# Self and cross attention of a decoder as one sequence of sixteen tiles, with two norms ahead and the causal gathers between the roots

## What was changed

The self and cross calls become one call of sixteen tiles: tile 8 is cross tile 0, and reads x of tile 0 once its self residual is added. Weights of a part are waited for at its first tile. In the prologue of every call both first norms and their transposes come ahead of the first projection. The cross normalisation of the sums has three small steps instead of five. In the causal block GpSimd gathers tile 1 ahead of everything else, and tile n + 2 behind the root of tile n; before it gathered tiles 1 and 2 ahead of the first root and tile n + 3 behind the root of tile n.

```diff
-def attention16(nc, C, tag, kind, w, ahead=None, slots=None, split=None):
-
-    cross, causal, biased = kind == "cross", kind == "causal", kind == "self"
+def attention16(nc, C, tag, segments, ahead=None, slots=None, split=None):
+
+
+    TILES = NT * len(segments)
+    CROSS = NT * [k for k, _ in segments].index("cross") if segments[-1][0] == "cross" else TILES
+    causal, biased = segments[0][0] == "causal", segments[0][0] == "self"
...
+        def of(n, name):
+            return segments[n // NT][1][name]
+
+        def crossed(n):
+            return n >= CROSS
...
+            if slots:
+                slots.fetch(pool, 1)
             pool.memset(V2[:, :, :, :, :], 0.0).then_inc(zeroed, 1)
...
                 pool.wait_ge(zeroed, 3)
-                for n in range(1, NROWS):
-                    slots.fetch(pool, n)
                 for n in range(NT):
                     root(n)
-                    if n + NROWS < NT:
-                        slots.fetch(pool, n + NROWS)
+                    if n + 2 < NT:
+                        slots.fetch(pool, n + 2)
                         if n < 4:
                             slots.rope.product(pool, (2, 3, 6, 7)[n])
                 for i in (0, 1, 4, 5):
                     slots.rope.product(pool, i)
-            elif biased:
-                for n in range(NT):
+            else:
+                for n in range(2):
                     root(n)
+                    wait_loaded(pool, n)
                     shift(n)
-            else:
-                root(0)
-                root(1)
-                shift(0)
-                shift(1)
-                for n in range(NT):
-                    if n + 2 < NT:
+                for n in range(TILES):
+                    if n + 2 < TILES:
                         root(n + 2)
+                        wait_loaded(pool, n + 2)
                         shift(n + 2)
-                    split.low(pool, n)
-                    if n >= 1:
+                    if crossed(n):
+                        split.low(pool, n - CROSS)
+                    if crossed(n - 1):
                         droot(n - 1)
-                droot(NT - 1)
+                droot(TILES - 1)
...
             turn(0)
+            turn(1)
             qk(0)
             values(0)
-            turn(1)
             scores(0)
...
                 u, sums = n % 2, O[:, :, HD]
+                before = n + 2 * max(n - CROSS, 0)
                 dve.wait_ge(o_ok, n + 1)
-                steps = 5 if cross else 1
+                if crossed(n):
+
+                    dve.tensor_copy(rs[:, 1, :], sums).then_inc(r_step, 1)
+                    dve.wait_ge(r_step, before + 1)
+                    dve.scalar_tensor_tensor(rs[:, 2, :], rs[:, 1, :], 1e-8, rs[:, 1, :], ALU.mult, ALU.add).then_inc(r_step, 1)
+                    dve.wait_ge(r_step, before + 2)
+                    before += 2
+                    sums = rs[:, 2, :]
                 dve.reciprocal(rs[:, 0, :], sums).then_inc(r_step, 1)
-                dve.wait_ge(r_step, n * steps + 1)
-                if cross:
-
-                    dve.tensor_tensor(rs[:, 1, :], sums, rs[:, 0, :], ALU.mult).then_inc(r_step, 1)
-                    dve.wait_ge(r_step, n * steps + 2)
-                    dve.tensor_scalar(rs[:, 1, :], rs[:, 1, :], 1e-8, None, ALU.add).then_inc(r_step, 1)
-                    dve.wait_ge(r_step, n * steps + 3)
-                    dve.reciprocal(rs[:, 2, :], rs[:, 1, :]).then_inc(r_step, 1)
-                    dve.wait_ge(r_step, n * steps + 4)
-                    dve.tensor_tensor(rs[:, 0, :], rs[:, 0, :], rs[:, 2, :], ALU.mult).then_inc(r_step, 1)
-                    dve.wait_ge(r_step, n * steps + 5)
+                dve.wait_ge(r_step, before + 1)
                 dve.tensor_tensor(cn[:, u, :].rearrange("p (h d) -> p h d", d=HD), O[:, :, 0:HD], bcast(rs[:, 0, :], 2, HD),
...
             norm_a(0)
             norm_b(0)
+            norm_a(1)
+            norm_b(1)
             k_mask(0)
             v_copy(0)
-            norm_a(1)
-            norm_b(1)
             soft(0)
...
+                    if n + 1 == CROSS:
+                        dve.tensor_scalar(rsbo[:, :], of(n + 1, "bo")[:, :], C["rs"][:, 0:1], None, ALU.mult).then_inc(ready, 1)
+                        dve.wait_ge(ready, 1)
...
-            w_c0["count"] += 16
...
+        w_c0["count"] += 16
         with first.stack:
-            attention16(nc, C, "a0", "self", w_a0, ahead=ahead)
-            attention16(nc, C, "c0", "cross", w_c0, split=split)
+            attention16(nc, C, "a0", (("self", w_a0), ("cross", w_c0)), ahead=ahead, split=split)
         rows = SlotRows(g, C, RopeTables(g, a, split.raw))
         C["rope"] = rows.rope
         moe_slots(nc, C, a, rows)
-        attention16(nc, C, "a1", "causal", w_a1, slots=rows)
+        attention16(nc, C, "a1", (("causal", w_a1),), slots=rows)
         attention128(nc, C, w_x)
```

More of the change, by code:

```diff
@@ L102, in attention16 @@
         sb, ps = m.sb, m.ps
-        wq, wk, wv, wo, loaded, nload = (w[k] for k in ("wq", "wk", "wv", "wo", "loaded", "count"))
-        bq, bk = w.get("bq"), w.get("bk")
-        bv, bo, gamma, beta = (w.get(k) for k in ("bv", "bo", "gamma", "beta"))
+        def of(n, name):
+            return segments[n // NT][1][name]
+        def crossed(n):
+            return n >= CROSS
         st = sb(f"{tag}st", [P, 2, 6])
@@ L119, in attention16 @@
             cmask16 = sb(f"{tag}cmask16", [P, HG, S], BF16)
-        if cross:
+        if CROSS < TILES:
             dl = sb(f"{tag}dl", [P, 2, D])
@@ L124, in attention16 @@
             dmv = sb(f"{tag}dmv", [P, 2, 4])
-        else:
-            mx = sb(f"{tag}mx", [P, H])
-            nb = sb(f"{tag}nb", [P, H])
-            PT = sb(f"{tag}PT", [P, 2, NP, P])
+        mx = sb(f"{tag}mx", [P, H])
+        nb = sb(f"{tag}nb", [P, H])
+        PT = sb(f"{tag}PT", [P, 2, NP, P])
         p_q = ps(f"{tag}pq", [P, 512])
@@ L156, in pair_of, with wait_loaded @@
             return 4 * g + 2 * r + i
+        def wait_loaded(eng, n):
+            if n % NT == 0:
+                w = segments[n // NT][1]
+                eng.wait_ge(w["loaded"], w["count"])
         @block.gpsimd
         def _(pool):
+            if slots:
+                slots.fetch(pool, 1)
             pool.memset(V2[:, :, :, :, :], 0.0).then_inc(zeroed, 1)
@@ L173, in shift @@
                 pool.wait_ge(hn_ok, n + 1)
-                pool.tensor_tensor(x[:, n, :], x[:, n, :], (beta if cross else bo)[:, :], ALU.add).then_inc(xb_ok, 1)
+                pool.tensor_tensor(x[:, n % NT, :], x[:, n % NT, :], of(n, "beta" if crossed(n) else "bo")[:, :], ALU.add).then_inc(xb_ok, 1)
             def droot(n):
-                u = n % 2
-                pool.wait_ge(dvar_ok, n + 1)
+                u, i = n % 2, n - CROSS
+                pool.wait_ge(dvar_ok, i + 1)
                 pool.tensor_tensor(dmv[:, u, 3:4], dmv[:, u, 2:3], neghalf[:, 0:1], ALU.pow).then_inc(drstd_ok, 1)
-                pool.wait_ge(drstd_ok, n + 1)
+                pool.wait_ge(drstd_ok, i + 1)
                 pool.wait_ge(xb_ok, n + 1)
-                xt, d = x[:, n, :], dl[:, u, :]
+                xt, d = x[:, i, :], dl[:, u, :]
                 for k, (dst_, src, other, op) in enumerate((
                         (d, d, dmv[:, u, 0:1].to_broadcast([P, D]), ALU.subtract), (d, d, dmv[:, u, 3:4].to_broadcast([P, D]), ALU.mult),
-                        (d, d, gamma[:, :], ALU.mult), (xt, xt, d, ALU.add))):
+                        (d, d, of(n, "gamma")[:, :], ALU.mult), (xt, xt, d, ALU.add))):
                     pool.tensor_tensor(dst_, src, other, op).then_inc(pool_step, 1)
-                    pool.wait_ge(pool_step, n * 4 + k + 1)
+                    pool.wait_ge(pool_step, i * 4 + k + 1)
             if slots:
                 pool.wait_ge(zeroed, 3)
-                for n in range(1, NROWS):
-                    slots.fetch(pool, n)
                 for n in range(NT):
                     root(n)
-                    if n + NROWS < NT:
-                        slots.fetch(pool, n + NROWS)
+                    if n + 2 < NT:
+                        slots.fetch(pool, n + 2)
                         if n < 4:
@@ L232, in q_copy @@
                     for g in range(DC):
-                        ins = act.activation(qT[:, u, g, :], p_qg[:, g, :], ACT.Identity, bias=(bk if cross else bq)[:, g:g + 1])
+                        bias = of(n, "bk" if crossed(n) else "bq")
+                        ins = act.activation(qT[:, u, g, :], p_qg[:, g, :], ACT.Identity, bias=bias[:, g:g + 1])
                     ins.then_inc(q_out, 1)
@@ L252, in ct_copy @@
                 act.activation(cT[:, n % 2, :, :], p_o[:, 0:D].rearrange("p (c t) -> p c t", c=DC), ACT.Copy).then_inc(ct_out, 1)
-            act.wait_ge(loaded, nload)
+            wait_loaded(act, 0)
             h_out(0)
+            h_out(1)
             q_copy(0)
[L257 to L260, removed]
```

(119 more changed lines are left out.)

## The program it belongs to

```python
x = x + self_attn(layernorm(x))           # 16 heads of 16, biases
x = x + cross_attn(layernorm(x), ctx)     # 16 heads of 16, clipped scores, mask, layernorm of the delta
x = x + moe(layernorm(x))                 # 32 experts, top 4, capacity 256, and a shared one
x = x + causal_attn(layernorm(x))         # 16 heads of 16
x = x + grouped_attn(layernorm(x), ctx)   # 16 query heads of 128, 4 key heads, rotary
x = x + moe_dense(layernorm(x))           # 64 experts and a shared one

def cross_attn(hs, at):
    q, k, v = heads(hs @ Wq.T + bq), heads(at @ Wk.T + bk), heads(at @ Wv.T + bv)
    scores = clip(where(attend, clip(q @ k.T / 4, -50, 50), -10000), -50, 50)
    probs = softmax(scores)
    probs = probs / (probs.sum(-1) + 1e-8)
    delta = rs * ((probs @ v) @ Wo.T + bo)
    return (delta - mean(delta)) / sqrt(var(delta) + 1e-5) * gamma + beta
```

## The kernel as it stood

| what | value |
|---|---|
| median of three runs | 1099.77 us (1099.46 to 1103.67) |
| the profiled execution's own time | 1104.6 us |
| its span | 1102.8 us |
| PE busy | 845.6 us, 77% of the span |
| DVE busy | 722.0 us, 65% |
| ACT busy | 486.8 us, 44% |
| POOL busy | 384.1 us, 35% |
| mean granted clock of TensorE | 0.893 |

### Profiler output for the unedited kernel

How to read it: one execution, slowest core, us unless ns; L and a number is a source line. 1 busy time by engine, 2 the same in 40 slices (tenths; PEclk the granted TensorE clock), 3 DMA queues, 4 the chain that set the end, 5 groups by cost and what they waited for, 6 DMA issues and landing times. The chain is left out here.

```text
span 1102.8 us, 17200 instructions
## 1 busy us (share of the span) xinstructions
PE 845.6 (77%) x5527; PEld 555.5 (50%) x5534; DVE 722.0 (65%) x1519; ACT 486.8 (44%) x1241; POOL 384.1 (35%) x348
## 2 busy tenths in 40 slices
PE   3995884343877716886788899888747999999997
PEld 2774663221666514663466667666633444444443
DVE  2772795654899916864778887776264655665565
ACT  0762441311555414552456555555343445454543
POOL 1110475366455465331544444343011121212120
PEclk9995897556999958996899999999857999999999
DMA  9900000222788621100000000000015443434441
GB/s 319 400 1 1 1 2 3 61 79 88 245 280 270 221 69 46 40 1 0 1 1 1 1 0 0 0 1 1 1 46 135 113 130 103 133 103 130 112 107 39
DMA packets 49346, 90.64 MB, mean 82 GB/s; under 512 B 7046, under 2 KB 30089, under 8 KB 48778
## 3 DMA queue, kind: packets, MB, share of 16 engines
q1 hardware_dynamic: 46218, 81.63, 23.8%
q0 software_dynamic: 3072, 8.30, 2.4%
HBM read 67.71 MB, written 22.29 MB: 82 GB/s over the span
## 5 line engine op out<-in xcount | busy, mean ns | idle before, releaser
L1182 POOL TENSOR_TENSOR m1ws<-m1raw,m1ws 128x768 f16<-128x768 f32 x33 | 55.0, 1668 | 219.1 <-ACT m1raw L1185 219.1
L716 POOL TENSOR_TENSOR xqr<-xqr,xt 128x512 f32<-128x512 f32 x48 | 61.2, 1275 | 140.0 <-DVE xt L1052 140.0
L1492 DVE TENSOR_TENSOR m1sg<-m1sg,m1Wb 128x512 f32<-128x512 f32 x66 | 62.2, 943 | 62.5 <-ACT m1sg L1410 52.0
L1452 PE MATMUL m1pg<-m1hs,m1ws 128*128 128x512 f16 x396 | 97.5, 383 | 3.9 <-PEq L58 3.9
L1463 PE MATMUL m1py<-m1ap,m1ws 128*128 128x512 f16 x396 | 96.3, 379 | 1.4 <-DVE m1ap L1504 1.4
L1452 PE MATMUL m1pu<-m1hs,m1ws 128*128 128x512 f16 x396 | 96.8, 381 | 0.0
L1414 ACT ACTIVATE m1ap<-m1ac 128x512 f16<-128x512 f32 x66 | 41.6, 630 | 117.2 <-DVE m1ac L1498 117.2
L1504 DVE TENSOR_TENSOR m1ap<-m1ac,m1ap 128x512 f16<-128x512 f32 x66 | 45.7, 692 | 45.9 <-ACT m1ap L1414 45.9
L1452 PEld LDWEIGHTS m1pg<-m1hs,m1ws 128*128 128x128 f16 x396 | 38.9, 98 | 51.4 <-issue 5.4
L1463 PEld LDWEIGHTS m1py<-m1ap,m1ws 128*128 128x128 f16 x396 | 38.6, 98 | 48.6 <-DVE m1ap L1504 2.3
L1452 PEld LDWEIGHTS m1pu<-m1hs,m1ws 128*128 128x128 f16 x396 | 39.0, 98 | 47.5 <-issue 1.4
(11 more groups left out here) (315 smaller groups left out, 2056.5 us busy)
## 6 DMA issues: line engine op xcount, KB each, us to landing
m1Wb<-wt_dram SPq DMA_DIRECT2D x66, 256.0 KB, 3.9
m1raw<-in_m_w SPq DMA_DIRECT2D x33, 384.0 KB, 4.2
slots_in<-zeros SPq DMA_DIRECT2D x1, 8192.0 KB, 26.7
m0rg<-in_m_wgu SPq DMA_DIRECT2D x32, 256.0 KB, 3.7
m0xg<-slots_in SPq DMA_DIRECT2D x32, 256.0 KB, 3.7
slots_out<-m0yo SPq DMA_DIRECT2D x32, 256.0 KB, 2.8
m0rd<-in_m_wd SPq DMA_DIRECT2D x32, 128.0 KB, 3.1
xwo<-in_x_wo SPq DMA_DIRECT2D x1, 2048.0 KB, 18.6
```

The source lines that it names most:

```text
L716: pool.tensor_tensor(blk, blk, t2[:, k % 2, :, :], ALU.add).then_inc(add_ok, 1)
L1182: pool.tensor_tensor(ws[:, u, 1, :], raw[:, u, :], ws[:, u, 0, :], ALU.subtract).then_inc(prep_ok, 1)
L1452: ins = pe.matmul(bank[:, :], part(ws, u, sw, c, which), hs[:, sh, c, CH * q:CH * q + CH], start=(k == 0), stop=(k == 5))
L1492: dve.tensor_tensor(sg[:, q, :], sg[:, q, :], Wb[:, u, CH * q:CH * q + CH], ALU.mult).then_inc(sw_ok, 1)
```

## Forecast, written ahead of the run

It took the blocks' meeting to be all on the path, because the expert stage begins only when x is complete. Terms: -23 - 4.5 - 1 + 3 = -25.5 us; 1099.8 - 25.5 = 1074 us, range 1066 to 1081 us.

## Timing with the edit

The edit saved 2.9% of the run time.

The changed kernel took 1069.5 us (median, 1067.61 to 1070.7) where the kernel before took 1101.15 us on the same chips (1099.46 to 1103.67): 31.65 us less, a ratio of 0.9709 with a 95% interval of 0.9689 to 0.9728.

What follows compares the result with a forecast made beforehand.

Steps and rivals of the forecast that it cites:

- The meeting of the blocks: Self tile 5 to cross tile 0: 48.2 us should become about 25.3 us as one sequence, so some 23 us go.
- The shorter normalisation of the cross sums: Cross tiles: two of five dependent steps go, about 0.55 us in each of 8 tiles, 4.5 us gained.
- The 0.37 us: Cross normalisation: the cost read for one dependent small step that goes; 0.6 us a tile estimated with the waits between.
- the 0.55 us forecast: Cross normalisation: the part of 0.6 us a tile that counts, since TensorE waits 1.07 us per tile for this chain.
- Both first norms ahead in the self block: Self block: removes a TensorE wait before the first scores but delays the first projection; 1 us gained.
- The causal block: Causal block, gathers reordered and second root behind a train: 3 us lost, between 3 us gained and 7 us lost.
- the price of a train of gathers: Causal loop: a tile with four gathers behind its root takes 10.34 us, without 8.08 us; one more tile pays 2.3 us.

## Looking back

### Why the prediction was right

The main cause of the 31.65 us is that the self block no longer runs dry before the cross block fills. With self and cross attention put back as two calls, and everything else as changed, the kernel took 1087.63 us instead of 1069.5 us: 18.1 us. Between the products of probabilities by values of self tile 5 and cross tile 0 the traces show 48.2 us before, 42.5 us with two calls, 22.6 us as one sequence. The time, 1069.5 us, lies in the predicted 1066 to 1081 us and 4.5 us under the predicted 1074 us; but of the four terms only the first was right: the second was too large, the third too small, and the fourth had the wrong sign.

That the time still fell into the range is in part luck. The prediction put at nothing a move of ScalarE's work that the change also makes and that costs 9.0 us: with that work put back where it was, the kernel took 1060.52 us, below the range. This loss hid that the other terms gave more than was forecast.

**The meeting of the blocks: 23 us forecast.** 25.5 us in the traces. 19.9 us of it (42.5 - 22.6) are the single sequence. The other 5.7 us came with the shorter filling of the cross block, as the kernel with two calls already has it: there TensorE waits 1.1 us for the second norm, where before it waited 3.67 us for it ahead of the first scores:

```profile
112.47 0.69 PE L281 MATMUL c0pv<-ident,c0hn 128*128 128x128 f32 x2 [3.67 <-DVE c0hn L405]
```

That speaks for the reordered norms and not for the later split, behind whose first part ScalarE before still waited 1.54 us for VectorE; but no run tried the two apart.

**The shorter normalisation of the cross sums: 4.5 us forecast.** This step failed. It priced the small steps by their mean durations and took them to be free of other engines. The 0.37 us that it read for one of them was already a step held up by GpSimd: before, the step took 0.18 us in the first cross tile, with GpSimd idle, and 0.37 us in a steady one, where it ended with GpSimd's work on the cross delta (VectorE, then GpSimd):

```profile
124.55 0.18 DVE L461 TENSOR_TENSOR c0rs<-c0rs 128x16 f32<-128x16 f32 x1
...
132.82 0.37 DVE L461 TENSOR_TENSOR c0rs<-c0rs 128x16 f32<-128x16 f32 x1
```

```profile
131.85 1.30 POOL L186 TENSOR_TENSOR c0dl<-c0dl,c0dmv 128x256 f32<-128x256 f32 x2
```

A steady cross tile went from 8.44 us to 8.68 us instead of falling. The prediction overlooked that the change also puts ScalarE's part of the weight split behind the tile's own exponential instead of a tile ahead. GpSimd's subtraction of 1.65 us then starts just as VectorE comes to its small step, which reads two operands from SBUF, and that step takes 1.28 us (median of eight tiles) instead of 0.17 us, ending 0.02 us after the subtraction. With ScalarE's part alone moved back a tile earlier the step took 0.176 us, a tile 7.42 us and the kernel 1060.52 us, 9.0 us less. With the five steps put back in the changed kernel, it took 1071.54 us: the shortening earns 2.0 us as the change stands, at the edge of the spread. With the split in its old place the three steps make the tile 8.44 - 7.42 = 1.0 us shorter than the five did before, which is more than the 0.55 us forecast; this rests on two traces, and no run had five steps and the old split in one sequence. The Trainium skill, "SBUF — State Buffer", section "SBUF: two separate sides", says that VectorE and GpSimd share a pair of ports which whichever starts first keeps for its whole instruction, where VectorE's instruction has two SBUF inputs and GpSimd's reads SBUF, or where VectorE's runs in a 2-port performance mode. The traces agree: 1.28 us against 0.17 us for the step with two SBUF inputs, while the statistics, with one SBUF input, took their usual 0.42 us from 121.09 us on, inside GpSimd's work on the cross delta (120.99 to 122.30 us in the changed kernel).

**Both first norms ahead in the self block: 1 us forecast.** Too small. The first product of probabilities by values moved from 34.28 us to 30.32 us, and with the norms put back behind the projection, in self and causal block alike, the kernel took 1073.28 us, 3.8 us more. Before, VectorE began the second norm only behind the mask and the copy of the first tile, and the first scores stood behind its transpose in TensorE's order.

**The causal block: 3 us lost, forecast.** The sign was wrong, and the size is small. With that block put back wholly, gathers and norms, the kernel took 1070.65 us, so the change gains about 1 us there, within the spread, and 3.9 us in the traces (117.7 us against 113.8 us for the block); with the gathers alone put back it took 1069.07 us, no difference. The step that failed is the price of a train of gathers, 2.3 us a tile, read from two neighbouring tiles of one profile, 10.34 us with a train and 8.08 us without. The first of them holds a wait of 1.73 us ahead of its reciprocal, the second none (kernel before, VectorE):

```profile
457.67 0.26 DVE L451 RECIPROCAL a1rs<-a1po 128x16 f32<-128x16 f32 x1 [1.73 <-DMA slots_out<-m0yo]
...
465.76 0.26 DVE L451 RECIPROCAL a1rs<-a1po 128x16 f32<-128x16 f32 x1
```

The trace names no gather for this wait but the stores of the expert stage, the last of which was issued at 383.4 us, ahead of the first gather; so it was something else. With the order of before in that block the same tile, train and all, took 8.09 us and the one without 8.38 us: the price was not the train's. In the changed kernel two tiles with a train and no product of tables take 8.10 and 8.40 us, one without a train 8.38 us; those of 9.9 us have GpSimd's product of 1.28 us running at the same time as VectorE's four additions of gathered rows, which then take 3.7 to 3.85 us instead of 2.04 us. The block in the trace of before was 121.0 us long, with three such waits of 1.7 us; with the same order of work in that block and the rest as changed it was 117.7 us long and had none of them. The 3.3 us between the two are close to the 3.5 us by which that profiled execution of before lay above its median. What made the waits is open.

Undone one at a time, the meeting gives 18.1 us, the norms 3.8 us, the shorter normalisation 2.0 us, the causal block 1.2 us (which includes its share of the norms): 25 us of 31.65 us. The 5.7 us of the shorter filling, which vanish from view once the filling itself is gone, come close to the remainder of 6.5 us; they were not measured apart, so that remainder is not shown to be theirs.

### What to carry to other kernels

Two blocks of the same pipeline that stand one behind the other cost a run-dry, a barrier and a filling; read that price as the time between equal instructions on either side, less the tiles that would have passed: here 23 us were read so and 25.5 us were found in the traces when the blocks were joined. When an instruction moves on one engine, ask when its consumer on another engine will now run and what that will run into: here a split moved by one tile on ScalarE cost 9 us through GpSimd and VectorE. A difference between two neighbouring tiles of one profile is a price of whatever differs between them, so name all that differs before charging one of them: here it was a wait of 1.73 us, and not the train of gathers.

### What the runs showed of the hardware that was not expected

A VectorE instruction on 128 x 16 values took 1.28 us instead of 0.17 us while GpSimd subtracted two operands of 128 x 768 (1.65 us), and 0.98 us in the version with five steps, where it had one SBUF operand and a constant. The four additions of gathered rows (128 x 256 each) took 3.85 us instead of 2.04 us against a GpSimd product of 1.28 us, longer by 1.8 us, more than the product itself lasted. In the tile before it the first of the four took 2.13 us, having begun 0.56 us ahead of the product; what held it is open.

Before the change TensorE's granted clock at the meeting of the two blocks was 0.68 in the mean of 48.2 us; it was 1.00 (2.4 GHz) from 35 to 82 us, in which TensorE was busy 44.1 of 47 us, and 0.50 (1.2 GHz) from 88 to 103 us, behind the gaps of the block running dry. Eight matmuls of a projection took 2.08 us at 103.48 us and 1.16 us in steady work, so the filling began at about half speed as well as with gaps.
